# One indirect transfer in flight at a time in the second layer's expert stage

### Which function is being tuned?

```python
combine = _route(xf, router_weight, router_bias)   # (tokens, 16), four nonzero each
out = jnp.zeros_like(xf)
for e in range(E):
    g = xf @ w_gate[e].T
    u = xf @ w_up[e].T
    y_e = jax.nn.silu(g) * u @ w_down[e].T
    out = out + combine[:, e:e + 1] * y_e
h = h + out
```

### Which lines change?

GpSimd waits on the semaphore of its indirect transfers before it issues the next one: for the scatters of all chunks but the first, for the gathers of all chunks but the last. The step at which VectorE adds a pair of gathered blocks is spread out, 4.6 steps apart in place of 2.3.

```diff
--- before.py
+++ after.py
@@ -1075,7 +1075,7 @@
 
         combine_at = {}
         for g, (c, first) in enumerate(groups):
-            combine_at[g] = flow.chunk_end[c] + 7 + math.ceil(2.3 * ((first - chunks[c][0]) // 2 + 1))
+            combine_at[g] = flow.chunk_end[c] + 7 + math.ceil(4.6 * ((first - chunks[c][0]) // 2 + 1))
 
         block = ctx.enter_context(nc.Block())
 
@@ -1137,8 +1137,12 @@
 
             def scatter(c):
                 pool.wait_ge(routed, c + 1)
+                sent = 0
                 for n in range(*chunks[c]):
                     for k in range(GROUP_K):
+                        if c > 0 and sent > 0:
+                            pool.wait_ge(scattered[c], 16 * sent)
+                        sent += 1
                         pool.indirect_dma_start(out=d["rows"][c][0:rooms[c] * P],
                                                 out_offset=bass.IndirectOffsetOnAxis(ap=row_of[:, n, k:k + 1], axis=0),
                                                 in_=own_rows(n), in_offset=None, bounds_check=rooms[c] * P - 1,
@@ -1155,8 +1159,14 @@
                         continue
                     if g >= RING:
                         pool.wait_ge(combined, g - RING + 1)
+                    got = 2 * GROUP_K * (g // RING)
                     for n in range(2):
                         for k in range(GROUP_K):
+                            if c < len(chunks) - 1:
+                                if n + k > 0:
+                                    pool.wait_ge(gathered[g % RING], 16 * (got + GROUP_K * n + k))
+                                elif first > chunks[c][0]:
+                                    pool.wait_ge(gathered[(g - 1) % RING], 16 * 2 * GROUP_K * ((g - 1) // RING + 1))
                             pool.indirect_dma_start(out=yg[g % RING][:, k, n, :], out_offset=None,
                                                     in_=d["results"][c][0:rooms[c] * P],
                                                     in_offset=bass.IndirectOffsetOnAxis(ap=row_of[:, first + n, k:k + 1], axis=0),
```

### What did one profiled run look like?

The page is one execution under the profiler, slowest core; times in us unless marked ns, Lnnn a source line. Parts: engine busy times, 40 slices in busy tenths (PEclk is TensorE's granted clock), DMA queues, the critical chain, the costliest instruction groups (busy, mean ns, idle before and its releaser), DMA issues. The chain is left out here.

```text
span 1796.5 us, 40591 instructions
## 1 busy us (share of the span) xinstructions
PE 1546.0 (86%) x15079; PEld 1369.4 (76%) x15110; DVE 1055.2 (59%) x2352; ACT 749.1 (42%) x1301; POOL 506.7 (28%) x437
## 2 busy tenths in 40 slices
PE   7979999999999978698826888888579999999994
PEld 5868888887888777598714666766479989999994
DVE  5746456546546556456765777777546466447452
ACT  4424344343344422254414666666123343343331
POOL 4034311210210024335662333333033232024031
PEclk9999999999999988799967998899569999999997
DMA  7215612421420041356740000000723233223232
GB/s 254 106 53 191 218 63 94 141 89 66 142 90 31 2 168 65 112 164 204 217 118 5 1 2 2 0 0 2 280 82 96 90 85 107 78 79 123 78 90 71
DMA packets 105913, 173.22 MB, mean 96 GB/s; under 512 B 11168, under 2 KB 78880, under 8 KB 104864
## 3 DMA queue, kind: packets, MB, share of 16 engines
q1 hardware_dynamic: 89296, 130.04, 21.8%
q0 software_dynamic: 14016, 40.39, 7.0%
q10 hardware_dynamic: 2448, 0.61, 0.2%
HBM read 87.51 MB, written 83.49 MB: 95 GB/s over the span
## 5 line engine op out<-in xcount | busy, mean ns | idle before, releaser
L116 PE MATMUL e_p_gu<-e_w_hi,e_xt_hi 128*128 (+1 forms) x868 | 255.5, 294 | 6.1 <-DVE e_xt_lo L679 5.4
L116 PE MATMUL e_p_gu<-e_w_lo,e_xt_hi 128*128 (+1 forms) x868 | 249.5, 287 | 0.0
L116 PE MATMUL e_p_gu<-e_w_hi,e_xt_lo 128*128 (+1 forms) x868 | 249.3, 287 | 0.0
L1260 DVE SCALAR_TENSOR_TENSOR e_gated<-e_gated,e_share,e_p_gu 128x128 f32<-128x128 f32 x320 | 96.8, 344 | 173.0 <-ACT e_gated L1184 168.9
L116 PEld LDWEIGHTS e_p_gu<-e_w_hi,e_xt_hi 128*128 128x128 f32 x868 | 170.0, 196 | 7.6 <-issue 6.8
L116 PEld LDWEIGHTS e_p_gu<-e_w_lo,e_xt_hi 128*128 128x128 f32 x868 | 170.4, 196 | 0.0
L116 PEld LDWEIGHTS e_p_gu<-e_w_hi,e_xt_lo 128*128 128x128 f32 x868 | 170.2, 196 | 0.0
L1184 ACT ACTIVATE e_gated<-e_p_gu 128x256 f32<-128x256 f32 x160 | 61.1, 383 | 235.1 <-PE e_p_gu L116 234.2
L116 PE MATMUL e_p_y<-e_w_hi,e_hid_hi 128*128 (+1 forms) x434 | 142.2, 328 | 1.1 <-DVE e_hid_lo L696 0.8
L1160 POOL DMA_INDIRECT e_xn<-results,e_row_of x64 | 66.3, 1035 | 227.9 <-issue 180.5
L116 PE MATMUL e_p_y<-e_w_lo,e_hid_hi 128*128 (+1 forms) x434 | 123.1, 284 | 0.0
(11 more groups left out here) (329 smaller groups left out, 4347.9 us busy)
## 6 DMA issues: line engine op xcount, KB each, us to landing
results<-e_y SPq DMA_DIRECT2D x81, 256.0 KB, 2.2
e_moved<-rows SPq DMA_DIRECT2D x40, 272.0 KB, 2.9
pa_x<-in_x SPq DMA_DIRECT2D x7, 1536.0 KB, 6.5
e_moved<-rows SPq DMA_DIRECT2D x41, 256.0 KB, 4.0
w_qk_in<-in_we SPq DMA_DIRECT2D x24, 384.0 KB, 6.2
we_parts<-w_qk_in SPq DMA_DIRECT2D x24, 384.0 KB, 2.3
we_parts<-a_e_lo SPq DMA_DIRECT2D x24, 384.0 KB, 2.4
rows<-a_zero SPq DMA_DIRECT2D x8, 1088.0 KB, 5.8
```

The costliest lines, as they stand in the source:

```text
L116: mm = eng.matmul(out, lhs[a], rhs[b], start=start and n == 0, stop=stop and n == len(terms) - 1, skip_group_check=skip)
L1260: last = dve.scalar_tensor_tensor(gated[h % 2][:, b, :], gated[h % 2][:, b, :], share[x % 2][:, b, j:j + 1], up[:, b, :], ALU.mult, ALU.mult)
```

### How long did it take before?

| | us |
|---|---|
| median of three runs | 1798.58 |
| the profiled execution's own time | 1798.3 |
| its span in the trace | 1796.5 |
| TensorE busy in the span | 1546.0 (86%) |
| VectorE busy | 1055.2 (59%) |
| ScalarE busy | 749.1 (42%) |
| GpSimd busy | 506.7 (28%) |
| 64 gathers (line 1160), mean 1.035 each | 66.3 |
| 56 scatters (line 1142) that read `e_xn`, mean 0.992 each | 55.6 |

### What was expected?

TensorE was taken to bound the kernel where the change acts; 1798.6 + 23 (first stall) + 11 (second) + 2 (clock) = 1834.6, about 1835 us, with about 1815 at a 2.8 us period and 1855 at 3.6.

### Faster or slower?

Run time went up by 3.2%.

The changed kernel takes 1857.27 us (median of 10 runs, 1851.06 to 1865.23) against 1798.58 us before (10 runs, 1794.52 to 1806.34); the ratio is 1.0321, with a 95% interval of 1.0299 to 1.0344. It is slower.

What follows compares the result with a forecast made beforehand.

Steps and rivals of the forecast that it cites:

- the two places: TensorE's first turns of the second chunk's and of the last chunk's rows, forecast to stall about 23 and 11 us.
- TensorE bounds the stage, and GpSimd's transfers matter only where a chunk comes too late: Where the change acts, TensorE runs nearly back to back in fixed order; GpSimd's transfers matter only where rows come late.
- A period of 3.1 us for a scatter, 2.5 us of landing and 0.6 to start again: GpSimd's awaited scatters: each costs 3.1 us, landing 2.5 us after issue plus an estimated 0.6 us to start again.
- The first stall, 23 us: Second chunk's first turn: 24 scatters and a load are done at 1451.7 against 1429.1, so TensorE stands about 23 us.
- Gathers at 3.4 us, and a second stall of 11 us: Last chunk's first turn: 24 gathers at 3.4 us and 8 scatters take 109 us against 98.2, stalling about 11 us.
- The later combines hardly stall VectorE: VectorE's combines, placed later by the change, should hardly make it wait; no time was added for them.
- The last gathers are unchanged: Gathers of the last chunk, at the end: the change leaves them as they were, no time added.
- The granted clock dips, 2 us: TensorE's granted clock may dip behind the two stalls, costing 2 us.
- the forecast's own sum: Whole kernel: 1798.6 before plus stalls of 23 and 11 us plus 2 us of clock, 1834.6 us.
- strongest way to end not slower: Landing wait overlaps the issue, a period of 2.5 us: first stall 8 us, second none, 1807 us in all.

### Why the prediction came out as it did

The changed kernel took 1857.3 us against 1798.6 before; 1835 was forecast, so the direction and the two places were right and the loss was 59 us in place of 36. **Main cause:** with one indirect transfer in flight, a scatter costs 3.54 us in place of 1.29 and a gather 3.90 in place of 1.31, and at two places the rows of a chunk are then not there when TensorE, which works in a fixed order, comes to turn them. TensorE stands 32.9 us at the second chunk's first turn and 16.3 us at the last chunk's. With two transfers in flight and the same later combines the kernel took 1797.5 us, a ratio of 0.9995 to the kernel before.

- *TensorE bounds the stage, and GpSimd's transfers matter only where a chunk comes too late*: right. GpSimd waited 259 us in all, and the stage grew by 61 us.
- *A period of 3.1 us for a scatter, 2.5 us of landing and 0.6 to start again*: this is the step that failed, in size. Undisturbed it is 3.21 us (2.4 of landing, 0.8 to the start of the next). But seven of the 23 intervals were longer, 3.4 to 5.0 us, because a landing was late; beside each of them the trace has a load or an instruction fetch, and no run isolated what delays a landing. The median landing, 2.5 us, was the wrong number for a chain of waits: in the kernel before the landings went up to 5.2 us and overlapped, so that the late ones cost nothing; laid end to end, every late one is paid in full. The mean is 3.54.
- *The first stall, 23 us*: 32.9 us, for that reason: 23 x 3.54 in place of 23 x 3.1 is 10 us, the whole miss. Up to the first gather behind it the stage is 34.0 us longer. With the waits of the scatters alone the kernel took 1830.4 us.
- *Gathers at 3.4 us, and a second stall of 11 us*: the place and the mechanism were right, gathers first and the eight scatters behind them. The size was not, and the 3.4 us had no row behind it: at 3.90 us for a gather and 3.47 for a scatter the way from the first gather to the turn took 120.8 us in place of the 109 forecast; before the change it was 98.2. So the turn comes 22.6 us later. (The forecast counted 24 gather periods; the first scatter starts 1.31 us behind the last gather, so there are 23, which took 2.6 us off the miss.) With the second chunk's scatters left free, which takes out the first stall alone, the kernel took 1822.5 us, and TensorE still waited 14.6 us for that load.
- *The later combines hardly stall VectorE*: half wrong. The spread alone cost nothing (1795.8 us, ratio 0.998, interval 0.996 to 1.0001). But three combines of the second chunk waited 1.5, 5.7 and 3.3 us for their gathers, and TensorE, which needs VectorE, fell back 9.3 us there. In the changed kernel this is no loss on top: TensorE's 16.3 us at the load are what was left of the wait for the rows. Where only the gathers await each other, it is nearly the whole loss: 1810.3 us, with 9.4 us of falling back and 0.7 us at the load.
- *The last gathers are unchanged*: not quite. The third chunk's gathers ran until 1830.3 us, so that the last chunk's eight began about 2.4 us later than TensorE's end alone would have let them.
- *The granted clock dips, 2 us*: it fell to 0.56 in the first stall and stood at 0.95 in the 44 us behind. In the order of TensorE's turns the shift grows by 1.5 us behind the first stall and by 2.1 us behind the second. No run isolated the clock.

The pieces add up: 34.0 us at the first stall and right behind it, 22.6 at the last chunk's first turn, 2.1 behind it and 2.4 at the end are 61 us, which is what the stage grew by.

The forecast had said that the time scales with the period, 1855 us at 3.6 us. Put into the forecast's own sum, the measured periods give 1859 us, near the 1857 us measured, in part by luck: the one gather period too many (2.6 us) stands in that sum, and the 2.4 us at the end do not. The "strongest way to end not slower", a period of 2.5 us with nothing between a landing and the next start, did not come: 0.8 us lie between the two. (Its first stall is 8.8 us by the forecast's own terms, not 8; the time of 1807 us fits 8.8.)

A page bears on the size. The Trainium skill, "DMA: Bandwidth & Descriptors", section on the anatomy of one DMA, puts a transfer issued by GpSimd at about 2.0 us plus its bytes at 436 GB/s, nearly all of the fixed part being the way to the confirmed landing. By that a scatter of 128 x 272 x 4 = 139,264 bytes takes 2.3 us, an estimate. The trace agrees for an undisturbed one, with 2.4 us.

### What carries over to other kernels?

A chain of awaited transfers is priced by the mean time from issue to landing and on to the next issue, late landings included, not by the median landing of transfers that overlapped. Multiply it by the number of transfers ahead of the first consumer in the issuing engine's order, all kinds together, and compare with the time to that consumer. Here 24 gathers stood ahead of 8 scatters, and neither kind alone made TensorE wait there for more than 0.7 us, while both made it wait 16.3. If a limit on transfers in flight is wanted, two with a semaphore each cost nothing here, and one cost 3.2%.

### What did the runs show of the hardware?

Late landings do not need loads and stores beside them. The two views below are of two single scatters of the changed kernel, issued at 1402.64 and 1409.07 us, each between its own issue and the next, with no load or store of the kernel in either (queue: packets, MB, share; issue: us to landing). The first landed in 2.4 us:

```profile
q0 software_dynamic: 48, 0.14, 11.9%
...
rows<-e_xn,e_row_of POOLq DMA_INDIRECT x1, 2.4
```

The second took 4.3 us, and what else ran was one packet in each of the two queues that bring instructions:

```profile
q0 software_dynamic: 48, 0.14, 7.5%
q8 instruction: 1, 0.02, 1.4%
q14 instruction: 1, 0.01, 0.5%
...
rows<-e_xn,e_row_of POOLq DMA_INDIRECT x1, 4.3
```

The single packets of the trace show where the time goes. Each scatter ends with sixteen packets of 4 bytes. Fifteen of them had started 2.05 us after the issue in the first scatter and 2.08 us after it in the second. The sixteenth started at 2.07 us in the first, but at 3.22 us in the second, which is 1412.29 us; a packet of 16 KB in queue q8 had run from 1411.20 to 1412.31 us. (The trace does not tell which of the 16 DMA engines a packet ran on.)

The scatters issued at 1387.31, 1397.83 and 1420.53 (4.09, 4.81 and 3.97 us to the next) look much the same: fifteen such packets in time, the sixteenth late (after 2.8, 3.5 and 2.7 us), the last packet of data late too, and an instruction packet beside them. No such packet ran from 1424 to 1453 us, while TensorE stood still: the eight intervals there are 3.20 to 3.23 us each. Loads act otherwise: in the two long intervals with a pair's load beside the scatter, from 1372.08 and 1382.88, all sixteen were late (the first of them started after 2.7 and 2.6 us, against 1.9). So the landing of one transfer seems to be delayed by instruction fetches of a busy program, by 0.8 to 1.8 us at a time. Not every fetch does it: in the intervals that began at 1539.81 and 1580.78 one came after the landing or was over before the transfer's own packets, and they lasted 3.29 and 3.22 us. It is a coincidence in time, seen in one trace; no run took the fetches away.
